# A mixture-of-experts block: work taken off VectorE, a third row buffer, a new cyclic order of three engines, and combining in 16 batches

## The diff under test

The constant bias `bo` and its share of the logits are no longer added by GpSimd and VectorE: TensorE puts them into PSUM first, as a product of a row of ones with a high and a low part (`bor`), and the attention products accumulate on it. The running count of rows by expert is kept by TensorE (`psTot`) and copied by ScalarE (`region_ends`) instead of being summed by VectorE. Copies of the best logits, of the deviations and of the indices as float are gone, since the instructions read or write the kept arrays directly. The input statistics are finished in four chunks of 1, 1, 2 and 4 groups, not by group, and the input arrives in four transfers. A third row buffer lies in spent room of `xin`. The lists of TensorE, ScalarE and VectorE have a new order, with 16 steps in place of 14. The tail takes 16 batches, all reads issued without waits, and SyncE issues the stores.

```diff
+    RB = 3
+    CHUNKS = [(0, 1), (1, 2), (2, NG // 2), (NG // 2, NG)]
...
+
+        RING = G * K * ROW
+        assert 2 * NS * E + NT * E <= RING <= 3 * G * D and RING + (E - 1) * R * ROW <= (EARLY + 1) * G * D
         spare = xin[:].rearrange("p t d -> p (t d)")
+        row = [row01[:, 0], row01[:, 1], spare[:, 0:RING].rearrange("p (g k f) -> p g k f", g=G, k=K)]
...
             sp.dma_start(xin_v[:, BG:2 * BG], x_v[:, BG:2 * BG]).then_inc(s_xin[1], 16)
...
-            sp.dma_start(xin_v[:, 2 * BG:NB], x_v[:, 2 * BG:NB]).then_inc(s_xin[2], 16)
+            for c in (2, 3):
+                at = slice(CHUNKS[c][0] * BG, CHUNKS[c][1] * BG)
+                sp.dma_start(xin_v[:, at], x_v[:, at]).then_inc(s_xin[c], 16)
...
             for v in range(V):
                 sp.wait_ge(s_back[v], 16 * R * ((NS - 1 - v) // V + 1))
-            for c in range(NG):
-                if c >= B:
-                    sp.wait_ge(s_o, c - B + 1)
-                sp.dma_start(yback[:, c % B].rearrange("p (b u) k d -> p b (u k d)", u=TB),
-                             ys_v[:, c * BG:(c + 1) * BG]).then_inc(s_yb[c % B], 16)
-            sp.wait_ge(s_out, 16 * NG)
+            for b in range(NB):
+                sp.dma_start(yback[b].rearrange("p u k d -> p (u k d)"), ys_v[:, b]).then_inc(s_yb[b], 16)
+            for b in range(NB):
+                sp.wait_ge(s_o, b + 1)
+                sp.dma_start(out_v[:, b], x2_v[:, b]).then_inc(s_out, 16)
+            sp.wait_ge(s_out, 16 * NB)
...
-            pool.wait_ge(s_bo, 32)
-            for c in range(3):
-                pool.wait_ge(s_xin[c], 16)
-                n = G if c < 2 else NT - 2 * G
-                t0 = c * G
-                for q in range(t0, t0 + n, G):
-                    pool.tensor_tensor(x2[:, q:q + G, :], xin[:, q:q + G, :],
-                                       bobc[:].unsqueeze(1).to_broadcast([P, G, D]), ALU.add).then_inc(s_xb, 1)
...
+                    after(pe, s_x2, g)
+                    if g == 0:
+                        pe.wait_ge(s_ws, 4)
+                    for a in range(G // 2):
+                        for h in range(2):
+                            pe.matmul(psO4[:, a], oner, bor[:, h:h + 1, :].to_broadcast([1, 2, D + E]),
+                                      start=h == 0, stop=False)
                     pe.wait_ge(s_qT, g + 1)
                     pe.wait_ge(s_gm, g + 1)
-                    after(pe, s_x2, g)
                     for j in range(G):
-                        mm = pe.matmul(psO4[:, j // 2, j % 2, :], qT[:, j, :], gm[:, j // TB, :], start=True, stop=True)
+                        mm = pe.matmul(psO4[:, j // 2, j % 2, :], qT[:, j, :], gm[:, j // TB, :], start=False, stop=j % 2 == 1)
                     mm.then_inc(s_psO, 1)
...
-                    pe.matmul(psPos, tri[:], mask[:], start=True, stop=False)
+                    pe.wait_ge(s_mask, g + 1)
+                    pe.matmul(psPos, tri[:], mask[:, g % 2], start=True, stop=False)
                     for j in range(G - 1):
-                        pe.matmul(psPos[:, j + 1:G, :], ones[:], mask[:, j:j + 1, :].to_broadcast([P, G - 1 - j, E]),
-                                  start=False, stop=False)
-                    pe.matmul(psPos, ones[:], seen[:].unsqueeze(1).to_broadcast([P, G, E]),
-                              start=False, stop=True).then_inc(s_psPos, 1)
+                        mm = pe.matmul(psPos[:, j + 1:G, :], ones[:], mask[:, g % 2, j:j + 1, :].to_broadcast([P, G - 1 - j, E]),
+                                       start=False, stop=j == G - 2)
+                    mm.then_inc(s_psPos, 1)
+                    pe.wait_ge(s_base, g + 1)
+                    pe.matmul(psTot, onefull[:], base[0:1, g % 2, :], start=True, stop=False)
+                    for j in range(G):
+                        mm = pe.matmul(psTot, ones[:], mask[:, g % 2, j, :], start=False, stop=j == G - 1)
+                    mm.then_inc(s_psTot, 1)
...
             for n in STEPS:
-                if n == 2:
+                if n - 2 == NG - 1:
+                    warm_up()
                     turn_b1()
+                values(n - 1)
+                turn_q(n - 1)
                 out_weights(n - 1)
                 turn_x(n + 1)
-                if n - 2 == NG - 1:
-                    warm_up()
                 places(n - 2)
-                if n - 2 == NG - 1:
-                    count()
                 attend(n - 1)
                 share_of_x(n)
                 keys_of_x(n)
                 project(n + 1)
-                turn_q(n)
-                values(n)
+                if n == 0:
+                    pe.wait_ge(s_ws, 4)
+                    pe.matmul(psTot, onefull[:], regbase[:], start=True, stop=True).then_inc(s_psTot, 1)
...
+                    after(act, s_scat[g % RB], landed(g % RB, g))
+                    act.wait_ge(s_shift2, g + 1)
...
+                        t = g * G + j
+                        a = act.activation(row[g % RB][:, j, :, 0:D], x2[:, t:t + 1, :].to_broadcast([P, K, D]),
+                                           ACT.Identity, bias=shift2[:, t:t + 1], scale=rstd2[:, t:t + 1])
                     a.then_inc(s_row, 1)
+
+            def region_ends(g):
+                if group(g):
+                    act.wait_ge(s_psTot, g + 1)
+                    after(act, s_pos, g - 1)
+                    act.copy(base[:, g % 2, :], psTot).then_inc(s_base, 1)
...
             for n in STEPS:
                 out_weights(n - 2)
+                norms(n - 1)
+                high_w2(n - 2)
+                turned_x(n)
                 rows(n - 3)
-                turned_x(n)
+                if n + 1 in XSTEPS[:3]:
+                    deviation_of_x(XSTEPS.index(n + 1))
+                if n + 1 == XSTEPS[3]:
+                    deviation_of_x(3)
                 keys(n - 1)
-                high_w2(n - 2)
                 high_w1(n - 1)
-                deviation(n - 1)
+                region_ends(n - 2)
                 squares(n)
+                normalised(n + 1)
                 turned_q(n - 1)
-                normalised(n + 1)
-                norms(n)
+                deviation_of_x2(n - 2)
...
-            for c in range(NG):
-                act.wait_ge(s_yb[c % B], (c // B + 1) * 16)
-                for j in range(G):
-                    o = yback[:, c % B, j, 1, :]
-                    a = act.mul(o, o, gate[:, 1, c * G + j:c * G + j + 1])
+            for b in range(NB):
+                act.wait_ge(s_yb[b], 16)
+                for j in range(TB):
+                    o = yback[b][:, j, 1, :]
+                    a = act.mul(o, o, gate[:, 1, b * TB + j:b * TB + j + 1])
                 a.then_inc(s_o1, 1)
-                if c >= 1:
-                    act.wait_ge(s_o, c)
-                    act.dma_start(out_v[:, (c - 1) * BG:c * BG], x2_v[:, (c - 1) * BG:c * BG]).then_inc(s_out, 16)
-            act.wait_ge(s_o, NG)
-            act.dma_start(out_v[:, NB - BG:NB], x2_v[:, NB - BG:NB]).then_inc(s_out, 16)
...
+            def stats_of_x(c):
+                lo, hi = CHUNKS[c][0] * G, CHUNKS[c][1] * G
+                dve.wait_ge(s_xin[c], 16)
+                for t in range(lo, hi):
+                    b = dve.bn_stats(stats1[:, t, :], xin[:, t, :])
+                b.then_inc(s_st1, 1)
+
+            def variance_of_x(c):
+                at = slice(CHUNKS[c][0] * G, CHUNKS[c][1] * G)
+                dve.wait_ge(s_st1, c + 1)
+                dve.tensor_tensor(sv1[:, at], stats1[:, at, 1:3], stats1[:, at, 4:6], ALU.add)
+                dve.tensor_tensor(md1[:, at], stats1[:, at, 1], stats1[:, at, 4], ALU.subtract).then_inc(s_half1, 1)
+                dve.wait_ge(s_half1, 2 * c + 1)
+                dve.tensor_tensor(md1[:, at], md1[:, at], md1[:, at], ALU.mult).then_inc(s_half1, 1)
+                dve.wait_ge(s_half1, 2 * c + 2)
+                dve.scalar_tensor_tensor(out=var1[:, at], in0=md1[:, at], scalar=D / 4.0, in1=sv1[:, at, 1],
+                                         op0=ALU.mult, op1=ALU.add).then_inc(s_var1, 1)
+
+            def shift_of_x(c):
+                at = slice(CHUNKS[c][0] * G, CHUNKS[c][1] * G)
+                dve.wait_ge(s_std1, c + 1)
+                dve.reciprocal(rstd1[:, at], std1[:, at]).then_inc(s_rstd1, 1)
+                dve.scalar_tensor_tensor(out=mms1[:, at], in0=sv1[:, at, 0], scalar=0.5, in1=std1[:, at],
+                                         op0=ALU.mult, op1=ALU.subtract).then_inc(s_rstd1, 1)
+                dve.wait_ge(s_rstd1, 2 * c + 2)
+                dve.scalar_tensor_tensor(out=shift1[:, at], in0=mms1[:, at], scalar=-1.0, in1=rstd1[:, at],
+                                         op0=ALU.mult, op1=ALU.mult).then_inc(s_shift1, 1)
...
+            def moments(g):
+                if group(g):
+                    dve.wait_ge(s_st2, g + 1)
+                    dve.tensor_tensor(sv2[:], stats2[:, :, 1:3], stats2[:, :, 4:6], ALU.add)
```

(181 more changed lines are left out.)

218 lines of the change are left out of this document (87 added, 131 removed).

## What the kernel has to compute

```python
x = L0_attn_x                       # (16, 256, 128) float32
x = x + attn(layernorm(x))          # 16 heads of 8, q and k of unit length, no softmax
x = x + ffn(layernorm(x))
...
def attn(x):
    q = l2norm(heads(x @ Wq + bq)); k = l2norm(heads(x @ Wk + bk)); v = heads(x @ Wv + bv)
    out = einsum('bhij,bhjd->bhid', einsum('bhid,bhjd->bhij', q, k) / n ** sigmoid(m), v)
    return merge(out) @ Wo + bo
...
def ffn(x):                         # 8 experts, hidden width 512, the best 2 of each row
    topk_w, topk_idx = top_k(softmax(einsum('bsh,eh->bse', x, Wg)), 2)
    h = gelu(einsum('bsh,ehf->bsef', x, w1) + b1)
    eo = einsum('bsef,efh->bseh', h, w2) + b2
    return sum(topk_w[..., None] * take_along_axis(eo, topk_idx[..., None], axis=2), axis=2)
```

## The kernel as it stood

| what | value |
|---|---|
| time, median of 3 runs | 287.6 us (286.13 to 288.29) |
| the profiled execution: its own time, its span | 288.65 us, 286.9 us |
| busy in the span: TensorE, VectorE, ScalarE, GpSimd | 223.2, 203.8, 192.2, 161.2 us |
| attention stage, 0 to 121 us: TensorE, VectorE, ScalarE, GpSimd busy | 86.0, 93.8, 68.5, 67.8 us |
| expert stage, 121 to 264.8 us: the same | 137.2, 95.8, 113.5, 93.5 us |
| tail, 264.8 to 286.9 us: the same | 0, 14.2, 10.2, 0 us |

### Its profile

The page is one execution under the profiler, slowest core; times in us unless marked ns, Lnnn a source line. Parts: engine busy times, 40 slices in busy tenths (PEclk is TensorE's granted clock), DMA queues, the critical chain, the costliest instruction groups (busy, mean ns, idle before and its releaser), DMA issues.

```text
span 286.9 us, 5922 instructions
## 1 busy us (share of the span) xinstructions
PE 223.2 (78%) x1609; PEld 206.0 (72%) x1609; DVE 203.8 (71%) x698; ACT 192.2 (67%) x452; POOL 161.2 (56%) x182
## 2 busy tenths in 40 slices
PE   2855777888597597599999999999999999981000
PEld 1645655767496485399999999999999999981000
DVE  2538899979978985849766766666666666662485
ACT  4332587567738644689888888888888888870453
POOL 5318006774775777777766665555666665665000
PEclk9995999579759955769999999999999999998555
DMA  3999700111111135153366666666666656410996
GB/s 84 171 353 344 213 2 29 55 51 37 46 47 37 58 98 151 47 142 103 118 245 233 233 224 236 219 227 230 220 221 207 222 209 217 166 31 0 297 343 239
DMA packets 27030, 45.93 MB, mean 160 GB/s; under 512 B 4521, under 2 KB 16604, under 8 KB 26870
## 3 DMA queue, kind: packets, MB, share of 16 engines
q1 hardware_dynamic: 17766, 33.83, 36.2%
q0 software_dynamic: 4544, 8.44, 9.1%
q10 hardware_dynamic: 4688, 3.29, 3.9%
HBM read 17.57 MB, written 13.68 MB: 109 GB/s over the span
## 4 chain that ended last, share of the span: by engine, by line
PE 58%; DVE 22%; DMA 10%; ACT 4%; issue 2%; POOL 1%; SPq 1%; POOLq 0%; DVEq 0%; ACTq 0%
PE psO L677 7%; PE psG L677 6%; PE psO L680 5%; PE psG L680 5%; DMA xin<-in_L_attn_x 4%; PE psQK L659 4%; PE psQK L660 3%; DMA w1s<-ys 3%; PE psQK L661 3%; PE psQK L537 3%; PE psO L587 3%; PE psKV L555 3%; DVE n L947 2%; DVE n L957 2%; DVE stats L893 2%
## 5 line engine op out<-in xcount | busy, mean ns | idle before, releaser
L480 POOL DMA_INDIRECT xs<-row,slot x64 | 64.7, 1010 | 41.9 <-ACT row L716 23.4
L490 POOL DMA_INDIRECT ys<-qk,xin x60 | 63.5, 1058 | 34.3 <-DVE qk L1171 23.3
L1157 DVE TENSOR_TENSOR hThl<-w1s,hThl 128x512 fp32r<-128x512 f32 x78 | 50.1, 683 | 0.2
L818 ACT CAST hThl<-w1s 128x512 fp32r<-128x512 f32 x78 | 44.6, 624 | 1.0 <-PE psO L680 0.7
L808 ACT ACTIVATE w1s<-psQK,b1c 128x256 f32<-128x256 f32 x80 | 31.5, 482 | 3.1 <-PE psQK L661 3.1
L677 PE MATMUL psO<-w2hl,hThl 128*128 (+1 forms) x160 | 26.6, 288 | 1.1 <-DVE hThl L1157 1.1
L490 POOL DMA_INDIRECT ys<-sq,xin x18 | 19.2, 1069 | 11.9 <-DVE sq L1171 9.2
L677 PE MATMUL psG<-w2hl,hThl 128*128 (+1 forms) x152 | 25.2, 287 | 0.0
L677 PEld LDWEIGHTS psO<-w2hl,hThl 128*128 128x128 f32 x160 | 21.7, 190 | 1.2 <-issue 1.2
L680 PE MATMUL psO<-w2hl,hThl 128*128 (+1 forms) x160 | 22.3, 263 | 0.0
L680 PE MATMUL psG<-w2hl,hThl 128*128 (+1 forms) x152 | 21.2, 263 | 0.0
(11 more groups left out here) (217 smaller groups left out, 636.2 us busy)
## 6 DMA issues: line engine op xcount, KB each, us to landing
stage<-w1hl SPq DMA_DIRECT2D x31, 512.0 KB, 3.0
xin<-xs SPq DMA_DIRECT2D x39, 129.0 KB, 2.9
w1s<-ys SPq DMA_DIRECT2D x8, 512.0 KB, 5.7
w1s<-in_L_ffn_w SPq DMA_DIRECT2D x1, 2048.0 KB, 16.1
out<-x ACTq DMA_DIRECT2D x8, 256.0 KB, 4.8
xin<-in_L_attn_x SPq DMA_DIRECT2D x1, 1536.0 KB, 11.5
xs<-padrow ACTq DMA_DIRECT2D x2, 516.0 KB, 10.3
xs<-xs SPq DMA_DIRECT2D x8, 129.0 KB
```

The source lines that it names most:

```text
L480: pool.indirect_dma_start(out=xs, out_offset=bass.IndirectOffsetOnAxis(ap=slot[:, p, j, k:k + 1], axis=0), in_=row[:, p, j, k, :], in_offs ...
L490: pool.indirect_dma_start(out=ys, out_offset=bass.IndirectOffsetOnAxis(ap=xt[v][:, a, D:ROW].bitcast(I32), axis=0), in_=y[v][:, a, :], in_ ...
L818: act.copy(hTh[:, q, 2 * i:2 * i + 2, :], hT[:, q, 2 * i:2 * i + 2, :]).then_inc(s_hTh, 1)
L1157: dve.tensor_tensor(hTl[:, q, 2 * i:2 * i + 2, :], hT[:, q, 2 * i:2 * i + 2, :], hTh[:, q, 2 * i:2 * i + 2, :].bitcast(F32), ALU.subtract) ...
```

## On the chip

Slower: a run takes 0.61% more time than it did.

| kernel | median | runs | ratio to the kernel before, 95% interval |
|---|---|---|---|
| before | 288.46 us | 26 | |
| changed | 290.07 us | 26 | 1.0061 [1.0036, 1.0086] |

The change made the kernel slower by 0.6%, about 1.8 us (0.0061 x 288.46). The profiled execution of the changed kernel took 291.96 us, 1.9 us over the median, with a span of 289.6 us.

What follows compares the result with a forecast made beforehand. VectorE was taken to bound attention steps at the full clock, TensorE and VectorE together those at the low clock. Gains of 5.5, 2, 1 (start) and 1.5 us (tail) sum to 10 us: 278 us, range 271 to 285 us.

Steps and rivals of the forecast that it cites:

- VectorE sets the short steps of the kernel before: Attention stage, steps at the full clock: VectorE, busy 10.47 of 11 us, was taken to set the step.
- The seven removed instructions and part of the statistics: Attention stage, five steps set by VectorE: small instructions taken from it save 1.1 us a step, 5.5 us in all.
- the steps at the low clock: Attention stage, four steps with TensorE and VectorE both nearly full: 0.5 us saved in each, 2 us in all.
- The rival: Attention stage: TensorE's added products lengthen slow steps, one more pipeline step is paid; 291 us; chance of slower 0.08.
- The start gives 1 us: Start of the kernel: the input's large transfer is cut in two, so group 2 need not wait for group 7; 1 us.
- The tail gives 1.5 us: Last 22 us: reads without waits and smaller batches at the end save 1.5 us and no more.

## Review

### Why the prediction was wrong

The forecast was 278 us (271 to 285), from a gain of 10 us. Measured were 290.07 us against 288.46 us, slower by 0.6%. The main cause is one placement: the input statistics of the last four groups (16 VectorE instructions, 3.2 us, and four short ones) stand in the very step whose end needs them. ScalarE, which works its list in order, stood 3.52 us at their deviation, with the copies and squares of the running step behind it. That step took 16.5 us, and 16.2 to 16.4 us in the profiles of three other kernels that kept the batch there. With these statistics run two steps earlier, what is worked out from them one step earlier, and nothing else changed, the kernel took 283.72 us: 6.3 us less than the changed kernel, and 1.7% under the kernel before. That is about half of the 12 us between forecast and measurement. The second cause is the place of TensorE's added products, 2.3 us.

Point by point:

- *VectorE sets the short steps of the kernel before.* Supported: those steps run through VectorE on the chain, and with four small instructions a group taken away there, and nothing else, the kernel took 285.02 us, 3.0 us less. But the short steps themselves gave only 0.2 to 0.3 us each; most of the gain was one step at the lowered clock that came out shorter, and why it did is open.
- *The seven removed instructions and part of the statistics give 1.1 us in each of five steps, 5.5 us.* This step failed, for two reasons. The forecast counted the batched statistics as work removed and did not ask where the batch stands against its first reader; it should have priced the batch's 3.2 us in front of the fifth group's normalising. And it took VectorE as the engine that sets the step after the change too. A step at the full clock took 10.3 us after the change and about 10 us before. Seven copies a group put back into the changed kernel left this step at 10.3 us and the kernel at 289.45 us, as it was.
- *TensorE gains products and has little room, so the steps at the low clock give 0.5 us each, 2 us in all.* This failed as well: the added products were given no price of their own. The steps at a lowered clock did shorten, from 14.1 to 13.0 us, more than was counted, but there were three of them in place of two between 28 and 90 us, one with the batch, and the steps at the full clock grew. TensorE gained 12.5 us of records. The bias products and counts stand in its list between the turning of x and the router's products; only after the latter, the last to read the old copy of the turned x, may ScalarE write the new one. ScalarE waited 7.4 us for this between 30 and 100 us in the kernel before, and 21.6 us after the change. TensorE, ScalarE and TensorE again form a ring, and with VectorE relieved this ring sets the step. Moved to the head of TensorE's list, the products cost 2.3 us less (287.77 us); without the bias products, which leaves `bo` out, the kernel took 286.61 us, and its attention stage ended 11.2 us earlier in the profile, of which 6.0 us were lost again in the expert stage, where TensorE stood 3.8 us waiting for rows that GpSimd scatters.
- *The rival: added products lengthen the slow steps and one more pipeline step is paid, 291 us.* It had the outcome to 1 us, largely by luck. The products did cost time, but the slow steps as such did not lengthen, what the further pipeline step costs was not measured, and the larger loss, the batch, it did not have.
- *The start gives 1 us.* Right in kind and too small: the normalising of the third group begins at 28.2 us instead of 30.2 us.
- *The tail gives 1.5 us.* Right: from the last scatter of results to the end 22.5 us instead of 24.5 us.

With the batch ahead and the products moved the kernel took 281.36 us (0.9775 of before [0.9713, 0.9838]), all of the change's work still in it. So some 6.5 us of the forecast 10 us (0.0225 x 288) were there to be had, and two placements took them back. The remaining 3.4 us to the forecast were not followed up.

The Trainium skill, page Perfetto Trace Analysis, section Optimization Strategy, advises to find the gaps on the engine one optimises for and what semaphore blocks it, and says that the most-contended engine may change over time. This case's trace agrees with both. In the kernel before VectorE was busy 10.47 of 11 us in one stretch, and TensorE 10.74 of 12 us in the next. After the change VectorE was busy 9.36 of 10.40 us in a short step, and what pointed to the time were the gaps of ScalarE, 21.6 us before its copy of the turned x and 3.52 us at the batch.

### What to carry to other kernels

When work is gathered into one batch, ask for its first reader: a batch of four groups has to end before the first of the four is used, and in an engine that works in order everything behind its first reader waits too. When the engine that sets a loop is relieved, look for the ring of waits that sets it next, and put what is moved to another engine where that engine idles, not between two hand-overs of the ring. A test that tells quickly whether the relieved engine's time is worth anything is to put equal work back that nobody reads; it does not test the hand-overs that went with the work.

### What the runs showed of the hardware that was not expected

- A product of one contracted row takes as long as one of 128 rows. In the changed kernel's start, groups of TensorE from 5 to 11 us (busy, mean of one):

```profile
L506 PE MATMUL psQK<-wqk,negmean 128*128 128x256 f32 x2 | 1.2, 713 | 0.0
L508 PE MATMUL psQK<-brow,onerow 1*128 1x256 f32 x2 | 1.2, 710 | 0.0
```

  With 128 and 8 columns instead of 256, the products of the same line L506 took 502 and 372 ns. So adding a constant row by a product with a row of ones is not cheap: what it costs goes by its columns and not by its one row. The Trainium skill, page TensorE: Matmul & The Clock Gate, section Why this matters for your kernels, says that a product with 32 contracted rows takes the time of one with 128; this trace agrees, down to one row.
- Steps of 10.4 and 13.0 us of the changed kernel, with 61 and 60 matmuls, differ in the granted clock, 1.00 and 0.74, and small edits move it. In the changed kernel it was 0.66 to 0.80 from 37 to 67 us, with TensorE busy 9.92 of 10 us in one of these stretches; with both edits it was 1.00 throughout, with TensorE busy 7.98 to 8.14 of 10 us. So an edit can give back more than its own time: 3.2 us of statistics, only moved, gave 6.3 us, and one step fewer at the lowered clock was part of it. What sets the fall was not tested.
- GpSimd's scatters come to the fore when the attention stage gets short. One that takes 0.97 us is followed by the next some 1.28 us after its start, and there are 64 of them; with the bias products left out, the last started 21.6 us after the first product of the expert stage, and TensorE stood 3.83 us for the rows.
